# Latent stage: the core's own rows apart from the others, own tiles beside the query weights, a ring of quarter pieces

### Which function is being tuned?

```python
# x: (2, 4096, 4096)
q = rmsnorm(x @ wq_a.T, q_a_ln_w) @ wq_b.T          # wq_a (1024, 4096): query latents, own rows only
ckv_kpe = x @ wkv_a.T                               # wkv_a (320, 4096): key latents, every row
ckv, k_pe = ckv_kpe[..., :256], ckv_kpe[..., 256:]
kv = rmsnorm(ckv, kv_a_ln_w) @ wkv_b.T
k_pe = apply_rope(deinterleave(k_pe), cos, sin)
# then causal attention of 32 heads, the output projection, x + attention and a layer norm,
# a gated mixture of 64 rank-8 experts, x + experts and a layer norm
```

### Which lines change?

The input is laid out as two arrays: the own rows (eight tiles) and the other rows (eight groups of 384). Four own tiles have places that stay, and the other rows pass through five pieces of 6 KB a partition, each a quarter of a group's features. The query weights come first, in eight pieces, each with the same features of own tiles 0 to 2 beside it; TensorE computes the query latents of these three tiles piece by piece ("lock"). Then come the key weights, the tables and own tile 3, then the groups with own tiles 4 to 7 between them. The key latents are computed in twelve sets of one or three blocks, in PSUM banks that rotate between key and query work; a normed query tile has two buffers. A piece of the ring is refilled when the matmuls that read it are done. The two functions for the places of the keys and for the rotation follow the new order of blocks, with the same operations per block.

```diff
+        rows = x[b][order].reshape(8, 128, 4, 32, 128)
+        xo_r = C(np.transpose(rows[:, :, 0], (0, 3, 2, 1))).reshape(8, 128, 4096)
+        xn_r = C(np.transpose(rows[:, :, 1:], (0, 4, 3, 2, 1))).reshape(8, 128, 32 * 384)
...
+    v["own"] = m("own", 48 * KB, 32 * KB)
+    v["xg"] = [m(f"xg{i}", (80 + 6 * i) * KB, 6 * KB) for i in range(XRING)]
...
+SETS = [[(g, 0) for g in range(3)], [(3, 0)]] + [[(g, r) for r in (1, 2, 3)] for g in range(7)]
+SETS += [[(g, 0) for g in (4, 5, 6)], [(7, r) for r in (1, 2, 3)], [(7, 0)]]
+NSETS = len(SETS)
+BLOCKS = [sum(len(b) for b in SETS[:n + 1]) for n in range(NSETS)]
+BANKS = [[0, 1, 2], [3]] + [[0, 1, 2]] * 5 + [[3, 4, 5], [0, 1, 2], [3, 4, 5], [0, 1, 2], [3]]
+OWN_AT = [0, 1, 2, 2, 2, 2, 2, 2]
+
+def piece(kind, n, *turned):
+
+    return [(kind, n, 0), (kind, n, 1)] + list(turned[:1]) + [(kind, n, 2), (kind, n, 3)] + list(turned[1:])
+
+FRONT = [("lock", 0, q) for q in range(8)]
+FRONT += [("kv", 0, 0), ("tq", 0), ("kv", 0, 1), ("tq", 1), ("kv", 0, 2), ("kv", 0, 3), ("tq", 2)]
+FRONT += piece("own", 3, ("tk", 0)) + piece("kv", 1) + piece("kv", 2, ("tq", 3), ("tk", 1))
+for _g in range(4):
+    FRONT += piece("own", 4 + _g, ("tk", 2 + _g)) + piece("kv", 3 + _g, ("tq", 4 + _g))
+for _n in range(7, NSETS):
+    FRONT += piece("kv", _n, ("tk", _n - 1))
+FRONT += [("tk", NSETS - 1)]
...
+def bank_users():
+
+    users, seen = {}, {}
+    for kind, n, *q in FRONT:
+        if q and q[0] == 0:
+            mine = BANKS[n] if kind == "kv" else range(6) if kind == "lock" else [2 * OWN_AT[n], 2 * OWN_AT[n] + 1]
+            users[kind, n] = {seen[b] for b in mine if b in seen}
+            for b in mine:
+                seen[b] = ("own", b // 2) if kind == "lock" else (kind, n)
+    return users
...
-def pool_x(pool, d, v, s, g, q):
-
-    pool.dma_start(v["x"][g % 2][:, q * 4096:(q + 1) * 4096],
-                   d["x_r"][g][:, q * 4096:(q + 1) * 4096]).then_inc(s[f"x{g % 2}{q}"], 16)
+def pool_own(pool, d, v, s, t):
+
+    if t >= 4:
+        pool.wait_ge(s["kv_mm"], 2 if t == 7 else 1)
+    pool.dma_start(v["own"][:, t % 4 * 4096:t % 4 * 4096 + 4096], d["xo_r"][t]).then_inc(s[f"own{t}"], 16)
+
+def pool_group(pool, d, v, s, g):
+
+    for q in range(4):
+        u = 4 * g + q
+        was, part = divmod(u - XRING, 4)
+        if u >= XRING and part == 3:
+            pool.wait_ge(s["kv_mm"], was + 3)
+        elif u >= XRING:
+            pool.wait_ge(s["x_use"], 3 * was + part + 1)
+        pool.dma_start(v["xg"][u % XRING], d["xn_r"][g][:, q * 3072:(q + 1) * 3072]).then_inc(s[f"xg{u % XRING}"], 16)
...
 def pool_program(pool, d, v, s):
+    own = v["own"].rearrange("p (t c) -> p t c", t=4)
+    src = d["xo_r"].rearrange("t p c -> p t c")
+    for q in range(8):
+        pool.dma_start(v["wqa"][:, q * 4096:(q + 1) * 4096],
+                       d["wqa_r"][:, q * 4096:(q + 1) * 4096]).then_inc(s[f"wqa{q}"], 16)
+        pool.dma_start(own[:, 0:3, q * 512:(q + 1) * 512],
+                       src[:, 0:3, q * 512:(q + 1) * 512]).then_inc(s[f"oa{q}"], 16)
     for q in range(4):
         pool.dma_start(v["wkva"][:, q * 2560:(q + 1) * 2560],
                        d["wkva_r"][:, q * 2560:(q + 1) * 2560]).then_inc(s[f"wkva{q}"], 16)
-        pool_x(pool, d, v, s, 0, q)
     pool.dma_start(v["cos_k"], d["cos_k"]).then_inc(s["cosk"], 16)
     pool.dma_start(v["sin_k"], d["sin_k"]).then_inc(s["cosk"], 16)
-    for q in range(4):
-        pool.dma_start(v["wqa"][:, q * 8192:(q + 1) * 8192],
-                       d["wqa_r"][:, q * 8192:(q + 1) * 8192]).then_inc(s[f"wqa{q}"], 16)
-    for q in range(4):
-        pool_x(pool, d, v, s, 1, q)
-    for g in range(2, 8):
-        pool.wait_ge(s["ow_mm"], g - 1)
-        for q in range(4):
-            pool_x(pool, d, v, s, g, q)
+    pool_own(pool, d, v, s, 3)
+    for g in range(8):
+        pool_group(pool, d, v, s, g)
+        if g < 4:
+            pool_own(pool, d, v, s, g + 4)
     for i in range(4):
-        pool.wait_ge(s["ow_mm"], 7 if i < 2 else 8)
-        if i == 2:
+        pool.wait_ge(s["kv_mm"], NSETS - 2 if i == 0 else NSETS)
+        if i == 1:
             pool.dma_start(v["cos_o"], d["cos_o"]).then_inc(s["coso"], 16)
             pool.dma_start(v["sin_o"], d["sin_o"]).then_inc(s["coso"], 16)
         pool.dma_start(v["wqb"][i], d["wqb_r"][i]).then_inc(s[f"wqb{i}"], 16)
...
+def pe_free(pe, s, kind, n):
+
+    for who, m in sorted(USERS[kind, n]):
+        if who == "own":
+            pe.wait_ge(s["qn"], m + 1)
+        else:
+            pe.wait_ge(s["kv_cn"], BLOCKS[m])
+            pe.wait_ge(s["kv_kp"], m + 1)
+
+def pe_lock(pe, v, s, q):
+
+    pe.wait_ge(s[f"wqa{q}"], 16)
+    pe.wait_ge(s[f"oa{q}"], 16)
+    for kc in range(4 * q, 4 * q + 4):
+        for t in range(3):
+            mm = pe_query(pe, v, t, kc)
+            if kc == 31:
+                mm.then_inc(s["ow_mm"], 1)
+
+def pe_query(pe, v, t, kc):
+
+    for hh in range(2):
+        mm = pe.matmul(v["p"][f"psO{OWN_AT[t]}"][:, hh * 512:(hh + 1) * 512],
+                       v["own"][:, t % 4 * 4096 + kc * 128:t % 4 * 4096 + kc * 128 + 128],
+                       v["wqa"][:, kc * 1024 + hh * 512:kc * 1024 + hh * 512 + 512],
+                       start=(kc == 0), stop=(kc == 31))
+    return mm
+
+def pe_own(pe, v, s, t, q):
+
+    if q == 0:
+        pe.wait_ge(s[f"own{t}"], 16)
+        pe_free(pe, s, "own", t)
+    for kc in range(8 * q, 8 * q + 8):
+        mm = pe_query(pe, v, t, kc)
+    if q == 3:
+        mm.then_inc(s["ow_mm"], 1)
+
+def pe_kv(pe, v, s, n, q):
+
+    if n == 0:
         pe.wait_ge(s[f"wkva{q}"], 16)
-        pe.wait_ge(s[f"x{g % 2}{q}"], 16 * (g // 2 + 1))
-        if q == 0 and g >= 1:
-            pe.wait_ge(s["kv_cn"], 4 * g)
-            pe.wait_ge(s["kv_kp"], g)
-        for kc in range(8 * q, 8 * q + 8):
-            for blk in range(4):
-                mm = pe.matmul(p[f"psK{blk}"][:, 0:LATW], x[:, kc * 512 + blk * 128:kc * 512 + blk * 128 + 128],
-                               v["wkva"][:, kc * LATW:(kc + 1) * LATW], start=(kc == 0), stop=(kc == 31))
-    mm.then_inc(s["kv_mm"], 1)
-
-def pe_own(pe, v, s, g):
-
-    for q in range(4):
-        pe.wait_ge(s[f"wqa{q}"], 16)
-        if q == 0 and g >= 1:
-            pe.wait_ge(s["qn"], g)
-        for kc in range(8 * q, 8 * q + 8):
-            for hh in range(2):
-                own = v["x"][g % 2][:, kc * 512:(kc + 1) * 512:4]
-                mm = pe.matmul(v["p"]["psO"][:, hh * 512:(hh + 1) * 512], own,
-                               v["wqa"][:, kc * 1024 + hh * 512:kc * 1024 + hh * 512 + 512],
-                               start=(kc == 0), stop=(kc == 31))
-    mm.then_inc(s["ow_mm"], 1)
+    if q == 0:
+        pe_free(pe, s, "kv", n)
+    u = 4 * SETS[n][0][0] + q
+    if SETS[n][0][1]:
+        pe.wait_ge(s[f"xg{u % XRING}"], 16 * (u // XRING + 1))
+    for kc in range(8 * q, 8 * q + 8):
+        for i, (g, r) in enumerate(SETS[n]):
+            if r:
+                o = kc % 8 * 384 + (r - 1) * 128
+                x = v["xg"][u % XRING][:, o:o + 128]
+            else:
+                o = g % 4 * 4096 + kc * 128
+                x = v["own"][:, o:o + 128]
+            mm = pe.matmul(lat_bank(v, n, i), x, v["wkva"][:, kc * LATW:(kc + 1) * LATW],
+                           start=(kc == 0), stop=(kc == 31))
+    if q == 3:
+        mm.then_inc(s["kv_mm"], 1)
+    elif SETS[n][0][1]:
+        mm.then_inc(s["x_use"], 1)
...
+    if g >= 2:
+        act.wait_ge(s["tq_mm"], g - 1)
+    act.activation(v["qn"][g % 2], psO[:], AF.Copy, scale=ss[:, 2:3]).then_inc(s["qn"], 1)
```

More of the change, by code:

```diff
@@ L143, in prepare_inputs @@
         order = key_order(core)
-        x_r = C(np.transpose(x[b][order].reshape(8, 512, 32, 128), (0, 3, 2, 1))).reshape(8, 128, 32 * 512)
+        rows = x[b][order].reshape(8, 128, 4, 32, 128)
+        xo_r = C(np.transpose(rows[:, :, 0], (0, 3, 2, 1))).reshape(8, 128, 4096)
+        xn_r = C(np.transpose(rows[:, :, 1:], (0, 4, 3, 2, 1))).reshape(8, 128, 32 * 384)
         sin_s = np.concatenate([-sin[:, :32], sin[:, 32:]], axis=1)
-        cos_k = C(np.transpose(cos[order].reshape(32, 128, 64), (1, 0, 2))).reshape(128, 2048)
-        sin_k = C(np.transpose(sin_s[order].reshape(32, 128, 64), (1, 0, 2))).reshape(128, 2048)
+        cos_k = C(np.transpose(cos[order].reshape(8, 128, 4, 64), (1, 0, 2, 3))).reshape(128, 2048)
+        sin_k = C(np.transpose(sin_s[order].reshape(8, 128, 4, 64), (1, 0, 2, 3))).reshape(128, 2048)
         x_own = C(x[b][cols])
@@ L155, in prepare_inputs @@
         m = dict(shared)
-        m.update(x_r=x_r, cos_k=cos_k, sin_k=sin_k, x_own=x_own, cos_o=cos_o, sin_o=sin_o,
+        m.update(xo_r=xo_r, xn_r=xn_r, cos_k=cos_k, sin_k=sin_k, x_own=x_own, cos_o=cos_o, sin_o=sin_o,
                  amask=amask, amask_t=amask_t)
@@ L162 @@
 KB = 1024
+XRING = 5
 BASE = 16512
@@ L207, in layout @@
     v["Q"] = m("Q", 48 * KB, 64 * KB)
-    v["x"] = [m(f"x_{i}", (48 + 32 * i) * KB, 32 * KB) for i in range(2)]
```

(139 more changed lines are left out.)

2 lines of the change are left out of this document (removed).

### Where does the old version spend its time?

How to read it: one execution, slowest core, us unless ns; L and a number is a source line. 1 busy time by engine, 2 the same in 40 slices (tenths; PEclk the granted TensorE clock), 3 DMA queues, 4 the chain that set the end, 5 groups by cost and what they waited for, 6 DMA issues and landing times.

```text
span 2271.1 us, 57011 instructions; the slowest of 8 cores (2268.6 to 2271.1 us)
## 1 busy us (share of the span) xinstructions
PE 2131.9 (94%) x19528; PEld 1320.1 (58%) x19528; DVE 1236.5 (54%) x2778; ACT 1074.3 (47%) x2007; POOL 229.7 (10%) x928
## 2 busy tenths in 40 slices
PE   4499999978999999999999999999999999999995
PEld 2166663425777777777777777777644444444552
DVE  0001115568888888888888888888412211114576
ACT  0111214535777777777777777777600000001453
POOL 1000004450000000000000000000001110000000
PEclk9799999988999999999999999999999999999998
DMA  9998888001000000000000000000076666556124
GB/s 156 169 168 127 129 136 139 1 3 23 12 9 10 12 9 10 9 10 12 10 9 10 9 12 9 10 12 10 11 148 140 130 130 128 116 115 117 38 112 149
DMA packets 66480, 145.72 MB, mean 64 GB/s; under 512 B 38432, under 2 KB 42912, under 8 KB 56224
## 3 DMA queue, kind: packets, MB, share of 16 engines
q0 software_dynamic: 17168, 99.76, 26.7%
q1 hardware_dynamic: 49040, 42.31, 6.3%
HBM read 216.63 MB, written 16.78 MB: 103 GB/s over the span
## 4 chain that ended last, share of the span: by engine, by line
PE 90%; DMA 3%; DVE 2%; issue 2%; another core or an unknown queue 2%; ACT 1%; POOLq 0%; POOL 0%; ACTq 0%; DVEq 0%; SPq 0%
PE psE L739 19%; PE pv L603 12%; PE s L548 12%; PE s L582 11%; PE psK L486 6%; PE psO L500 5%; PE psC L652 5%; PE wk L529 5%; PE s L564 5%; PE wk L520 3%; PE psZ L771 3%; PE psY L808 2%; DMA x<-x_r 2%; PE s L578 1%
## 5 line engine op out<-in xcount | busy, mean ns | idle before, releaser
L1135 DVE TENSOR_REDUCE pm<-s 128x1 f32<-128x512 f32 x896 | 613.4, 689 | 130.1 <-PE s L548 111.1
L941 ACT ACTIVATE P<-s 128x512 bf16<-128x512 f32 x1152 | 595.4, 604 | 86.4 <-PE s L582 83.5
L548 PE MATMUL s<-K,Q 128*128 128x512 bf16 x1152 | 439.5, 382 | 21.7 <-DVE pm L1135 6.9
L739 PE MATMUL psE<-wo,Q 128*128 128x512 bf16 x2048 | 444.2, 380 | 4.1 <-SPq L358 3.6
L603 PE MATMUL pv<-Vx,P 128*128 128x129 bf16 x4608 | 357.2, 219 | 4.5 <-POOL P L455 0.6
L739 PEld LDWEIGHTS psE<-wo,Q 128*128 128x128 bf16 x2048 | 200.4, 98 | 246.2 <-issue 6.6
L603 PEld LDWEIGHTS pv<-Vx,P 128*128 128x128 bf16 x4608 | 300.9, 97 | 72.4 <-issue 9.1
L582 PE MATMUL s<-Q,K 128*128 128x128 bf16 (+3 forms) x4608 | 340.9, 215 | 0.0
L582 PEld LDWEIGHTS s<-Q,K 128*128 128x128 bf16 x4608 | 281.4, 98 | 84.4 <-issue 51.4
L1065 DVE TENSOR_TENSOR x<-psE,xres 128x512 bf16<-128x512 f32 x64 | 44.3, 692 | 356.7 <-PE psE L739 356.7
L931 ACT CAST Vx<-wk 128x512 bf16<-128x512 f32 x256 | 153.2, 599 | 172.5 <-PE wk L529 172.1
(11 more groups left out here) (119 smaller groups left out, 1840.9 us busy)
## 6 DMA issues: line engine op xcount, KB each, us to landing
x<-x_r POOLq DMA_DIRECT2D x32, 1024.0 KB, 24.2
wo<-wo_r POOLq DMA_DIRECT2D x32, 1024.0 KB, 9.7
xres<-x_own SPq DMA_DIRECT2D x16, 1024.0 KB, 9.9
out<-x SPq DMA_DIRECT2D x32, 512.0 KB, 3.7
wqa<-wqa_r POOLq DMA_DIRECT2D x4, 2048.0 KB, 77.9
wqb<-wqb_r POOLq DMA_DIRECT2D x4, 2048.0 KB, 24.0
A<-A_r POOLq DMA_DIRECT2D x32, 128.0 KB, 10.0
B<-B_r POOLq DMA_DIRECT2D x4, 1024.0 KB, 17.9
```

The lines of the kernel that those rows point to most:

```text
L548: pe.matmul(v["p"][f"s1_{n % 2}"][:], v["Q"][:, h * 1024 + t * 128:h * 1024 + t * 128 + 128], v["K"][h % 6][:, g * 512:(g + 1) * 512], sta ...
L739: mm = pe.matmul(v["p"][f"psE{t}"][:], v["Q"][:, h * 1024 + t * 128:h * 1024 + t * 128 + 128], v["wo"][k % 3][:, j * 512:(j + 1) * 512], s ...
L941: act.activation(v["P"][n % RING], v["p"][f"s2_{n % STEP}"][:], AF.Exp, scale=SOFTMAX_SCALE).then_inc(s["ex"], 1)
L1135: dve.reduce_max(top, v["p"][f"s1_{n % 2}"][:], axis=AX).then_inc(s["mx"], 1)
```

### What were the times without the change?

| | before |
|---|---|
| median of three runs | 2274.15 us |
| profiled execution, its own time | 2272.74 us |
| span in the profile, slowest core | 2271.1 us |
| spans of the eight cores | 2268.6 to 2271.1 us |
| TensorE busy | 2131.9 us (94%) |
| VectorE busy | 1236.5 us (54%) |
| ScalarE busy | 1074.3 us (47%) |
| rows (x), 32 transfers of | 1024 KB each |
| query weights (wqa), 4 transfers of | 2048 KB each |
| key weights (wkva), 4 transfers of | 640 KB each |
| cos and sin tables, one transfer each of | 512 KB |
| granted TensorE clock, mean of a core | 0.975 to 0.977 |

### What was expected?

TensorE was taken to bound the latents stage: 104 us, then 203 us of work to 307 us and a 5.6 us tail put the query projection at 313 us, 35 us earlier; about 2 us leaks; 2241 us, between 2231 and 2258 us.

### Did it help?

About level: a run takes 0.43% less time than it did.

The changed kernel takes 2263.63 us (median) beside 2273.15 us for the kernel before, measured again with it; the ratio is 0.9957 with a 95% interval of 0.9943 to 0.9972. That is 10 us faster where 33 us were forecast, and above the upper end of the stated range. All comparisons here leave out runs in which the cores of one die were held at a lower clock; medians quoted from a whole set of runs can include them.

The account below looks back on a forecast made before the run.

Parts of the forecast that it names:

- the stated range: Whole kernel: 2241 us predicted, between 2231 and 2258 us; within 2% of the kernel before given 0.91.
- the right stage: The latents stage, ending at the first query projection: predicted to end at 313 us, 35 us earlier than 347.7 us.
- start own tile 3 at 104 us: Latents stage start: 16.3 MB landed by 104 us as in the kernel before, with three query tiles and three key blocks done.
- need 203 us for the rest: Latents stage from 104 us: five query tiles 69.1 us, 29 key blocks 126.1 us, transposes about 7.5 us, to 307 us.
- The rival: Latents stage, from a follow-up's expectations: transfers set the end, delaying early query work moves the start under 10 us; no chance.
- The prediction's strongest case against the change: Latents stage: ring and short runs hold transfers at 120 GB/s, stage ends near 356 us, time 2282 us; no separate chance.
- small leaks of perhaps 2 us: Latents stage: late ring pieces after the last own tile, the bank release and the slow starting clock cost perhaps 2 us.
- The steady cycle: Latents stage: a cycle with an own tile takes 28.2 us and moves 4.2 MB in 24.5 us.
- The ring: Latents stage transfers after 104 us: 29.4 MB in 172 us at 171 GB/s, to 276 us, about 290 us with ring waits.
- the tail: End of the latents stage, up to the first query projection: stays 5.6 us.
- Everything behind is unchanged: From the first query projection to the kernel's end: no change in time.

### Why was the prediction wrong?

The prediction had the right stage, the right mechanism and the right direction, and it forecast 33 us of gain where 10 us came. In it, TensorE would do three query tiles beside the transfer of the query weights, start own tile 3 at 104 us, need 203 us for the rest, and start the query projection at 313 us instead of 347.7 us. On the slowest core it started at 334.9 us.

**The gain itself is the query work beside the weights' transfer.** With the three own tiles computed only after all query weights had landed, one after another, the query projection started at 358.7 us in the mean of the cores instead of 332.3 us: without that overlap the new order is slower than the kernel before (348.0 us; ratio of the times 1.0061). These 26.4 us are what is left of the overlap after the waits that it brings: computing the tiles one after another also took away 6.7 us in which TensorE waited for ScalarE to norm two tiles and 1.9 us (mean of the cores) for the first turned tile. The overlap by itself is thus an estimated 35 us. The rival, that the transfers set the end of the stage and the early work is worth little, would have allowed less than 10 us. The prediction's strongest case against the change, transfers held at 120 GB/s, came true for the first 25 us only (121 GB/s, then 166 and 168 GB/s).

**What failed first: that own tile 3 starts at 104 us, because the same 16.3 MB have then landed as in the kernel before.** It started at 113.5 us on the slowest core, 9.5 us late, and at 111.7 us in the mean. The bytes were the same but not the transfers: of the sixteen that bring the query weights and these three tiles, eight were in runs of 512 elements, and 121 GB/s moved in the first 25 us where the kernel before moved 137 GB/s. With these runs joined to 1536 elements it was 135 GB/s, with 2048 packets fewer for the same bytes, own tile 3 started 3.7 us and the query projection 3.8 us earlier (means of the cores). The Trainium skill's page "DMA: Bandwidth & Descriptors" ("Why small descriptors are slow (HBM only)") states a fixed overhead for each packet; the gain from longer runs at equal bytes agrees in direction. Then VectorE waited for the cos and sin tables at the head of its program and so held back the eviction of the first turned query tile until 104.7 us, and TensorE waited 3.4 us for it on the slowest core (0 to 3.5 us over the cores). With that wait moved to the first rotation, own tile 3 started at 110.0 us on the same core, on the landing of its own transfer, and the query projection 2.4 us earlier in the mean. With both, it started at 106.4 us, still on the landing of its transfer; where the last 2.4 us lie is open.

**What failed next: that 203 us lead from there to the last matmul, with small leaks of perhaps 2 us.** They took 216.1 us (113.5 to 329.6 us). The steady cycle was right, 27.8 us measured beside 28.2 us forecast. The leaks were mis-sized. TensorE waited 4.1 us ahead of the transposes of the last full key set: its norm and rotation take 6.3 us on ScalarE and VectorE, and only half of a one-block set (2.3 us of matmuls) lay in between, where the other full sets have 6.5 us. It waited 3.7 us for ring pieces and 0.5 us for an eviction. Behind two of these waits the clock was low (0.68 and 0.56 of full speed in the 5 us behind each): 48 matmuls took 8.4 instead of 6.7 us, and 16 took 4.4 instead of 2.3 us. Together that is 12.1 of the 13.1 us. With the transposes moved behind the last set the stretch took 3.6 us less and the query projection started 3.9 us earlier.

**The ring.** The prediction took the transfers as going on at 171 GB/s but for about 14 us of waits, and counted ring pieces that come late after the last own tile among the small leaks. The trace shows 2 GB/s from 245 to 250 us: five pieces are full while 13.8 us of query work read none of them, and then three key sets follow each other that need a piece of 768 KB every 3.3 us of matmuls, which at 171 GB/s takes 4.6 us; the third of them waits. The same standstill and the same waits (4.4 us) came when TensorE ran 26 us later, so they are not transfers that had fallen behind. That leaves the ring's depth, by argument: no kernel with a deeper ring was run. Moving the last own tile one set back moved the waits (3.4 us, in an earlier set) and did not remove them. The shortest time from the issue of a piece to its landing was 8.6 us. By the fit in the Trainium skill's page "DMA: Bandwidth & Descriptors" ("Anatomy of one DMA — SWDGE (gpsimd) path"), 2.0 us and the bytes at 436 GB/s, a piece would take an estimated 5.6 us for its 1.57 MB of fp32; the measurement is longer, and it decides.

**What held: the tail** from the last matmul to the query projection (5.4 us beside 5.6 us forecast), and that TensorE's own work, not the sum of the transfers, sets the stage from own tile 3 on: from there to the query projection the cores took 220.6 us in the mean, 220.7 us when own tile 3 started 26 us later, and 220.6 us when the longer runs let it start 3.7 us earlier.

**"Everything behind is unchanged" missed by 3 us.** From the first query projection to the end, the cores took 1921.8 us in the mean before and 1925.1 us after; on the slowest core 1923.4 and 1925.3 us. So of 12.8 us at the query projection, 10.9 us reached its span. The forecast also had one number for all cores. Before, they began the query projection within 1.0 us of each other, after the change within 4.7 us; the mean of the cores gained 15.6 us there, the slowest only 12.8 us.

With the three mended seams (longer runs, the later wait for the tables, the later transposes) and the moved tile in one kernel, the query projection started at 323.7 us, 8.6 us earlier than in the changed kernel, and the profiled execution took 2252.37 us instead of 2262.00 us. That is less than half of the 19.3 us between the forecast of 313 us and the mean of 332.3 us. What is left are waits seen in the traces but not tried: 6.7 us in which ScalarE norms two tiles before the first key set may write their banks, the ring (3.4 us), and 1.9 and 4.6 us at the last transposes, part of which the forecast's tail already held.

### What carries over to other kernels?

When a reordering makes one engine the limit on paper, walk through its order seam by seam and set beside each wait what really covers it: a half set of 2.3 us does not cover an eviction chain of 6.3 us that a half set of 6.5 us covered, but for 0.5 us, elsewhere. Count a ring in time, not in bytes: a stretch that reads nothing from it stops its transfers as soon as it is full, and what follows must be paid from its depth. And equal bytes do not land at an equal time: look at the length of their runs, and at any engine that waits at the head of its program for something that it needs only later.

### What did the hardware show that was not expected?

The attention stage, whose code is unchanged, takes about 3 us longer: from its first score matmul to the first matmul of the output projection it was 1152.4 us in the mean of the cores before, 1155.7 us after, and 1155.0 to 1156.0 us in six further variants of the changed kernel, wherever the stage before it ended. Of the 3.3 us, 1.9 us arise between 20 and 46 us behind the first score matmul, where matmuls are few. Windows of core 1 that begin 20 us and 40 us behind the first score matmul, of the kernel before:

```profile
515.50:535.50 20.00, 15.24 (x69) 5.03 (x69) 16.29 (x33) 7.86 (x15) 0.64 (x6) 0.78 0.13 27
535.50:555.50 20.00, 19.98 (x270) 15.34 (x268) 16.64 (x41) 15.64 (x31) 1.36 (x12) 1.00 0.04 10
```

and of the changed one:

```profile
503.50:523.50 20.00, 15.40 (x55) 5.03 (x53) 15.03 (x31) 7.16 (x13) 0.64 (x6) 0.67 0.07 14
523.50:543.50 20.00, 19.83 (x261) 14.83 (x260) 17.25 (x42) 15.00 (x30) 1.30 (x12) 0.99 0.04 9
```

In both kernels the clock is at half speed in the 20 us ahead of these (0.50, with 20 matmuls in 20 us); in the changed one it comes back later (0.67 and 0.99 instead of 0.78 and 1.00), and 23 fewer matmuls are done in these 40 us. The other cores show the same: in the first of these windows the clock was 0.71 to 0.90 before and 0.50 to 0.67 after. Where the rest of the 3.3 us arises was not followed up. The Trainium skill's page "TensorE: Matmul & The Clock Gate" ("The HAM clock gate") says that the slow level is the default and that activity releases it, which fits the rows. Why it comes later here is open. The turn of the stages ahead of the attention also grew, from 3.7 to 5.1 us of TensorE's waiting for GpSimd's queue on every core; its cause was not tried either. Against both stands a part from the output projection to the end that is 1.6 us shorter (622.4 and 620.8 us in the mean), which leaves the 3 us by which the whole missed.
